# A transformer block on one Trainium2 core: edge counts by four 32-row windows, the gate's scaling taken out of the first expert product, two stores and two groups of transposes moved

## The diff under test

Each tile of 125 destinations has four windows (32, 32, 32 and 29 rows) instead of two, with units of 128 edges. A round is one unit of each window: four products side by side in four groups of 32 output rows. Nine rounds and a loop of rounds make one tile's counts. The source one-hots lie in a ring of four rounds and are made two chunks ahead; of every other round ScalarE makes the fourth. The destination one-hots of a tile are made at once. The loop's number of trips is one for all tiles. The rows of the first layer's scores are transposed, stored and loaded amid the second layer's h steps. ScalarE starts the stores of the attention's output, and the transposes mT of the merged tiles stand elsewhere. The first expert product takes z*w, split during the w2 steps, with a column for mean and bias; the factor 1/std and that column are applied as scale and bias when ScalarE reads the product, with a small operation ahead of each read. The first expert piece is split in two halves, and nine small products stand ahead of the first expert product.

```diff
-WIN = (64, 61)
-GROUPS = 3
-CHUNKS = 6
-SPAN = GROUPS * CHUNKS // 2
-ECW = 2 * EP + SPAN
+UNITS = 2 * EP
+NW = 4
+WIN = (32, 32, 32, 29)
+SPAN = 9
+CHUNKS = (SPAN + 1) // 2
+ROUNDS = [[r for r in (2 * c, 2 * c + 1) if r < SPAN] for c in range(CHUNKS)]
+ECW = 2 * UNITS + SPAN
+OH_RING = 4
+LOOK = 2
 AHEAD = 3
+WARM = (4, 5)
...
-    between = {(half, fo): (lambda: some_count(1)) for half in range(2) for fo in range(KC) if half or fo >= FIRST_CHUNK}
+    between = {(half, fo): (lambda: some_count(1)) for half in range(2) for fo in range(KC) if half}
...
+                if (layer, g, t) == (1, 0, 1):
+                    x_step("asT", 0)
...
-    x_step("asT")
+    x_step("asT", 1)
...
+    x_step("mT", 0)
     x_step("av", 4)
+    x_step("mT", 1)
     f_step("v", 5)
-    for t in range(3):
-        x_step("mT", t)
+    x_step("mT", 2)
...
-MAX_AFTER = {("mix", 0, 0): (0,), ("mix", 0, 1): (1,), ("mix", 1, 0): (2,), ("mix", 1, 1): (3,),
-             ("mzT", 0): (4, 5), ("mix", 2, 2): (6,), ("agg", 1): (7,),
+MAX_AFTER = {("mix", 0, 0): (0,), ("mix", 0, 1): (1,), ("mix", 1, 0): (2,), ("mix", 1, 1): (3, 4),
+             ("mzT", 0): (5,), ("mix", 2, 2): (6,), ("mix", 3, 2): (7,),
...
+            def store_as(part):
+                lo, hi = AS_HEADS[part]
+                wait_freed(pool, ("asT", part))
+                pool.dma_start(as_scr[lo:hi, :], row_t[0:hi - lo, :]).then_inc(row_stored, 16)
...
+                        if (layer, g, t) == (1, 0, 3):
+                            store_as(0)
+                        elif (layer, g, t) == (1, 0, 4):
+                            pool.wait_ge(row_stored, 16)
+                            load_as_row(0)
+                            load_as_row(1)
...
-                wait_freed(pool, ("av", hp))
-                pool.dma_start(o_scr[128 * hp:128 * hp + 128, :], o_fm[:, hp % 2, 0:N]).then_inc(o_stored[hp % 2], 16)
...
+                    for r in ROUNDS[c]:
+                        n = SPAN * j + r
+                        pe.wait_ge(round_made, n + 1)
+                        if r % 2 == 0:
+                            pe.wait_ge(round_made_act, CHUNKS * j + c + 1)
                         for c0, w in ((0, 512), (512, N - 512)):
-                            for d in range(2):
-                                ins = pe.matmul(ps[64 * d:64 * d + WIN[d], b + c0:b + c0 + w], oh_d[:, od + GROUPS * d, 0:WIN[d]],
-                                                oh_s[:, o + d, c0:c0 + w], start=(c == 0 and i == 0), stop=False,
+                            for d in range(NW):
+                                ins = pe.matmul(ps[32 * d:32 * d + WIN[d], b + c0:b + c0 + w], oh_d[:, j % 2, d, r, 0:WIN[d]],
+                                                oh_s[:, NW * (n % OH_RING) + d, c0:c0 + w], start=(r == 0), stop=False,
                                                 skip_group_check=True)
-                        if c == 0 and i == 0:
-                            ins.then_inc(oh_used[j], 2)
-                    ins.then_inc(chunk_used, 1)
+                            if r == 0 and c0 == 0:
+                                ins.then_inc(oh_used[j], 1)
+                        ins.then_inc(round_used, 1)
                 elif name == "count":
                     j, = args
                     b = pb0(job)
...
+                        pe.wait_ge(oh_ready[j], q + 1)
+                        for c0, w in ((0, 512), (512, N - 512)):
+                            for d in range(NW):
+                                ins = pe.matmul(ps[32 * d:32 * d + WIN[d], b + c0:b + c0 + w], oh2_d[:, d, 0:WIN[d]],
+                                                oh2_s[:, d, c0:c0 + w], start=False, stop=False, skip_group_check=True)
+                        ins.then_inc(oh_used[j], 1)
...
+            for gate, n in ((gl_rstd, WARM[0]), (gl_ready, WARM[1])):
+                pe.wait_ge(gate, 1)
+                for _ in range(n):
+                    pe.matmul(ps[:, 0:128], ident[:, :], ident[:, :], start=True, stop=True)
+
+            def first_ready(k):
+
+                if k == 0:
+                    pe.wait_ge(pad_split, 1)
+                    pe.wait_ge(first_lo, 1)
+                elif k == KC // 2:
+                    pe.wait_ge(w_lo_ready, MOE0 + 1)
+                for half in range(2):
+                    pe.wait_ge(zw_split[half], k + 1)
...
+            def make_last(m):
+
+                j, c = divmod(m, CHUNKS)
+                if m == 0:
+                    load_last(0)
+                n = SPAN * j + ROUNDS[c][0]
+                if m:
+                    act.wait_ge(round_made_act, m)
+                act.activation(oh_sq[:, :], iota[:, :], ACT.Square, bias=e_col[:, 0, bass.ds(last_first[j] + ROUNDS[c][0], 1)], scale=-1.0
+                               ).then_inc(sq_made, 1)
+                act.wait_ge(sq_made, m + 1)
+                if n >= OH_RING:
+                    act.wait_ge(round_used, n - OH_RING + 1)
+                act.activation(oh_s[:, NW * (n % OH_RING) + NW - 1, :], oh_sq[:, :], ACT.Relu, bias=1.0, scale=-1.0
+                               ).then_inc(round_made_act, 1)
+                if c == CHUNKS - 2 and j < NT - 1:
+                    load_last(j + 1)
...
+                elif name == "w2":
+                    fo, half = args
+                    c = slice(313 * half, 313 * half + 313 - half)
+                    if fo == half == 0:
+                        wait_filled(act, ("v", KC - 1))
+                    wait_freed(act, job)
+                    act.activation(f0_hi[:, fo, c], z_fm[:, fo, c], ACT.Copy, scale=bias_col[:, 36 + fo:37 + fo]).then_inc(zw_hi_ready, 1)
...
+                    wait_freed(act, job)
+                    act.activation(f0_hi[:, fo, c], z_fm[:, fo, c], ACT.Copy, scale=bias_col[:, 36 + fo:37 + fo]).then_inc(zw_hi_ready, 1)
                 elif name == "av":
                     hp, = args
                     wait_filled(act, job)
                     if hp >= 2:
                         act.wait_ge(o_stored[hp % 2], 16 * (hp // 2))
                     free(act.activation(two(o_fm[:, hp % 2, :]), halves(b), ACT.Copy), job)
+                    wait_freed(act, job)
+                    act.dma_start(o_scr[128 * hp:128 * hp + 128, :], o_fm[:, hp % 2, 0:N]).then_inc(o_stored[hp % 2], 16)
...
+                    act.wait_ge(gate_ready, 1)
                     e = act.value_load(gate_idx[0:1, 0:1], min_val=0, max_val=NE - 1)
                     act.wait_ge(first_loaded, 16 * NE)
                     slot_free(act, MOE0)
-                    act.activation(w_hi[:, MOE0 % RING, :], first_raw[:, bass.ds(e, 1), :], ACT.Copy).then_inc(w_hi_ready, 1)
+                    for h, signal in enumerate((first_hi, w_hi_ready)):
+                        part = slice(384 * h, 384 * h + 384)
+                        act.activation(w_hi[:, MOE0 % RING, part], first_raw[:, bass.ds(e, 1), part].rearrange("p a n -> p (a n)"), ACT.Copy
+                                       ).then_inc(signal, 1)
                     split[0] += 1
-                    y_hi_part(1)
-                    y_hi_part(2)
                     act.wait_ge(gate_e_in, 1)
                     act.activation(gate_row[0:1, 4 * NE:5 * NE], gate_row[0:1, 3 * NE:4 * NE], ACT.Exp).then_inc(gate_e, 1)
...
-                        b = fcb[:, bass.ds(QC * it + c, 1)]
+                        b = mix_t[:, c % 3:c % 3 + 1]
                         v = halves(1024 * p)
-                        act.activation(two(gel_x[:, c % 3, :]), v, ACT.Identity, bias=b)
-                        act.activation(two(gel_u[:, c % 3, :]), v, ACT.Square, bias=b).then_inc(freed[2 * p], 1)
+                        act.activation(b, ps[:, 1024 * p + 825:1024 * p + 826], ACT.Identity, bias=fcb[:, bass.ds(QC * it + c, 1)],
+                                       scale=gl[:, 18:19]).then_inc(g_b, 1)
+                        act.wait_ge(g_b, QC * it + (c + 1))
+                        act.activation(two(gel_x[:, c % 3, :]), v, ACT.Identity, bias=b, scale=gl[:, 18:19])
+                        act.activation(two(gel_u[:, c % 3, :]), v, ACT.Square, bias=b, scale=gl[:, 18:19]).then_inc(freed[2 * p], 1)
...
+            def make_chunk(m):
+
+                j, c = divmod(m, CHUNKS)
                 if c == 0:
-                    first.append([dve.value_load(bounds[j:j + 1, d:d + 1], min_val=0, max_val=EP - 1) for d in range(2)])
-                if n >= 2:
-                    dve.wait_ge(chunk_used, n - 1)
-                o = 2 * GROUPS * (n % 2)
-                s, unit = c % 2, GROUPS * (c // 2)
-                for d in range(2):
-                    dve.tensor_tensor(oh_d[:, o + GROUPS * d:o + GROUPS * d + GROUPS, :],
-                                      iota_d[:, 2 * j + d:2 * j + d + 1, :].broadcast_to([128, GROUPS, 64]),
-                                      e_col[:, 1, s, bass.ds(first[j][d] + unit, GROUPS)].to_broadcast([128, GROUPS, 64]),
-                                      ALU.is_equal)
```

(149 more changed lines are left out.)

168 lines of the change are left out of this document (73 added, 95 removed).

## The program it belongs to

```python
x1 = relu(xn @ W_ah + b_ah)
for W, a_s, a_d, b in layers:                      # three
    h = (x1 @ W).reshape(N, 4, 192)
    as_n, ad_n = (h * a_s).sum(-1), (h * a_d).sum(-1)
    e = leaky_relu(as_n[src] + ad_n[dst], 0.2)     # one value per edge
    p = exp(e - segment_max(e, dst)[dst])
    out = segment_sum(p / segment_sum(p, dst)[dst] * h[src], dst)
...
a = attention(xf)                                  # ends in a product with W2_w
y = (a + xf - mean) / sqrt(var + eps) * ln1_w + ln1_b   # mean and var over all values
gate = softmax(mean over rows of (y @ r_w + r_b)); vals, idx = top_k(gate, 2)
hmid = gelu(y @ fc_w[idx] + fc_b[idx]); m = sum of vals * (hmid @ proj_w[idx] + proj_b[idx])
```

## Where the time went without the edit

| what | value |
|---|---|
| time, median of 3 runs | 1243.4 us (1243.08 to 1244.96) |
| profiled execution, its own time | 1241.69 us |
| its span | 1239.8 us |
| granted TensorE clock, mean | 0.986 |
| PE busy | 1189.1 us (96%) |
| VectorE (DVE) busy | 752.0 us (61%) |
| ScalarE (ACT) busy | 492.3 us (40%) |
| GpSimd (POOL) busy | 163.3 us (13%) |
| share of PE in the chain that ended last | 76% |

### Profiler output for the unedited kernel

How to read it: one execution, slowest core, us unless ns; L and a number is a source line. 1 busy time by engine, 2 the same in 40 slices (tenths; PEclk the granted TensorE clock), 3 DMA queues, 4 the chain that set the end, 5 groups by cost and what they waited for, 6 DMA issues and landing times.

```text
span 1239.8 us, 20133 instructions
## 1 busy us (share of the span) xinstructions
PE 1189.1 (96%) x7847; PEld 1150.7 (93%) x7847; DVE 752.0 (61%) x1538; ACT 492.3 (40%) x761; POOL 163.3 (13%) x240
## 2 busy tenths in 40 slices
PE   7999999898999999999998889999999999999997
PEld 7887878898999999999997889999999999999996
DVE  6889884987697746375332577624652465236743
ACT  5421223267836746122123067413641364136510
POOL 3022322633211201013002010100000000000000
PEclk9999999899999999999999989999999999999998
DMA  6324434654642523632223352222222222222211
GB/s 158 115 72 120 104 86 126 184 166 103 135 124 75 134 63 110 174 97 83 77 71 130 103 140 84 70 77 77 77 77 77 77 77 77 77 70 71 70 33 62
DMA packets 142411, 121.06 MB, mean 98 GB/s; under 512 B 12208, under 2 KB 133172, under 8 KB 142322
## 3 DMA queue, kind: packets, MB, share of 16 engines
q1 hardware_dynamic: 125980, 79.60, 22.6%
q0 software_dynamic: 16016, 39.86, 12.1%
q10 hardware_dynamic: 326, 0.37, 0.2%
HBM read 106.74 MB, written 12.93 MB: 97 GB/s over the span
## 4 chain that ended last, share of the span: by engine, by line
PE 76%; DVE 10%; ACT 3%; DMA 3%; issue 3%; POOL 2%; DVEq 1%; SPq 0%; ACTq 0%; POOLq 0%
PE ps L930 48%; PE ps L941 18%; PE ps L1033 6%; PE ps L1067 1%; DVE w_lo L1510 1%; DVE oh_s L1631 1%; DVE junk L1587 1%; DMA o_scr<-o_fm 1%; DVE prob L1568 1%; PE ps L953 1%; DVE junk L1770 1%; PE ps L1127 1%; DMA as_row<-as_scr 1%; DVE stats L1527 0%; DMA rows<-mz_scr 0%
## 5 line engine op out<-in xcount | busy, mean ns | idle before, releaser
L930 PE MATMUL ps<-f_hi,w_hi 128*128 128x314 f32 x1008 | 246.1, 314 | 8.6 <-DVE w_lo L1901 5.8
L930 PE MATMUL ps<-f_hi,w_lo 128*128 128x314 f32 x1008 | 241.8, 310 | 0.0
L930 PE MATMUL ps<-f_lo,w_hi 128*128 128x314 f32 x1008 | 241.6, 309 | 0.0
L1510 DVE TENSOR_TENSOR w_lo<-w_raw,w_hi 128x768 fp32r<-128x768 f32 x185 | 177.9, 987 | 35.2 <-ACT w_hi L1253 34.8
L941 PE MATMUL ps<-w_hi,f_hi 128*125 128x384 f32 x540 | 186.0, 344 | 2.8 <-issue 1.6
L930 PEld LDWEIGHTS ps<-f_hi,w_hi 128*128 128x128 f32 x1008 | 174.7, 192 | 12.3 <-issue 10.0
L941 PE MATMUL ps<-w_lo,f_hi 128*125 128x384 f32 x540 | 182.3, 338 | 0.0
L941 PE MATMUL ps<-w_hi,f_lo 128*125 128x384 f32 x540 | 182.2, 337 | 0.0
L930 PEld LDWEIGHTS ps<-f_lo,w_hi 128*128 128x128 f32 x1008 | 174.1, 192 | 0.0
L930 PEld LDWEIGHTS ps<-f_hi,w_lo 128*128 128x128 f32 x1008 | 173.3, 191 | 0.0
L1463 ACT ACTIVATE w_hi<-w_raw 128x768 fp32r<-128x768 f32 x90 | 73.6, 840 | 167.8 <-PE ps L930 167.8
(11 more groups left out here) (257 smaller groups left out, 1527.2 us busy)
## 6 DMA issues: line engine op xcount, KB each, us to landing
w_raw<-in_L_ffn_proj_w_dram SPq DMA_DIRECT2D x48, 384.0 KB, 3.4
w_raw<-in_L_ffn_fc_w_dram SPq DMA_DIRECT2D x47, 384.0 KB, 3.7
w_raw<-in_L_ffn_W_w_dram SPq DMA_DIRECT2D x24, 384.0 KB, 4.1
rows<-mz_scr POOLq DMA_DIRECT2D x24, 312.5 KB, 5.5
w_raw<-in_L_gnn_W_dram SPq DMA_DIRECT2D x18, 384.0 KB, 3.9
w_raw<-in_L_mix_w_qkv_dram SPq DMA_DIRECT2D x18, 384.0 KB, 6.8
w_raw<-in_L_gnn_W_out_dram SPq DMA_DIRECT2D x18, 384.0 KB, 4.5
h_scr<-h_st POOLq DMA_DIRECT2D x30, 188.5 KB, 5.2
```

The source lines that it names most:

```text
L930: ins = pe.matmul(ps[:, b + o:b + o + HT], w, x[:, k, c0:c0 + HT], start=(k == 0 and i == 0), stop=(k == nk - 1 and i == 2))
L1510: return dve.tensor_tensor(w_lo[:, n_slot, :], w_raw[:, n_raw, :], w_hi[:, n_slot, :].bitcast(F32), ALU.subtract)
```

## A guess before measuring

The prediction took TensorE to bound the kernel nearly everywhere, with VectorE close behind in the counts. Savings of 12 + 1.5 + 3 + 5 = 21.5 us gave 1222 us, range 1211 to 1233 us.

## On the chip

Change in run time: -0.59%.

The changed kernel takes 1235.94 us (median of 4 runs, 1235.07 to 1237.18) where the kernel before took 1243.24 us: a ratio of 0.9941, 95% interval 0.9927 to 0.9954. It is faster by 7.3 us; 21.5 us were predicted. The profiled execution has a span of 1235.4 us (1237.18 us by its own time).

What follows compares the result with a forecast made beforehand.

Steps and rivals of the forecast that it cites:

- the sum: Whole kernel: savings of 12 + 1.5 + 3 + 5 = 21.5 us, so 1222 us.
- Counts: Stage of the counts: 50 four-window sets at 0.38 us, 12 us fewer; one-hots made further ahead save 1.5 us.
- Score rows: Where the heads start: first layer's rows already in place, 3 us back from TensorE waits (4.0, 2.9 us) and clock 0.91.
- Gate: First expert product: 2 us back of the 5.8 us wait for its first piece, 3 us of the clock's cost.
- Merged tiles and stores: Moved mT steps of the merged tiles and moved stores: put at zero.
- The strongest way to a slower kernel: Counts sets take 0.62 us, VectorE delays TensorE 8 us, mT steps wait, gate's gain gone: 1250 us; slower had chance 0.04.

## Review

### Why the prediction was right in its direction and wrong in its size

The prediction was 1222 us, 1211 to 1233 us; the kernel took 1235.94 us, above that range (1243.24 us before). Faster was right, and the size was a third of the forecast.

The main cause is a step that the prediction did not price. The change also moves the transposes of the second layer's maxima rows behind the third head's aggregation. ScalarE then copies them 13 us later, GpSimd stands 27.5 us in front of their store, and the rows that are loaded from it reach ScalarE late, which stands still for 9.8 us: TensorE waits 7.3 and 2.7 us, and the lead over the kernel before falls from 12.9 to 1.3 us. With this one step put back the changed kernel took 1223.31 us instead of 1235.94 us; with this one step moved in the kernel before, that took 1255.02 us instead of 1243.57 us. So it costs 11.5 to 12.6 us. The 1223.31 us lie 1.3 us from the forecast, and that nearness is partly luck, since other terms were off in both directions, as told below.

The step that failed is the sum. It was "12 + 1.5 + 3 + 5", with only the moved transposes of the merged tiles and the stores put at zero; the moved transposes of the maxima rows were in no term, nor were the new places of two head maxima, which the diff shows. The way of the maxima rows (transposes, ScalarE's copy, store, load, softmax) had little room, and the trace of before could show it: GpSimd issued the store at 300.71 us and the loads at 306.71 us, and ScalarE used the rows at 316.05 us, 9.3 us after the loads. In the changed kernel it took 8.5 us from the loads (305.17 us) to the use (313.66 us), with ScalarE waiting. From these two, an estimate: about 1 us of room for a copy that came 13 us late.

Counts (12 us from four groups side by side, and 1.5 us from fewer waits for one-hots): right in total, 13.1 us at the end of the h steps, and in the mechanism of the first part. The four groups do run together. The chain of waits has a chunk of two rounds as

```profile
45.99 0.65 PE ps L1102 x16
```

which is 0.65 us for two rounds, so 0.325 us for a round; two groups took 0.31 us for half as much (0.93 us for a chunk of three such sets), and 0.38 us was assumed. Fifty rounds are then 16 us, 15 fewer than the 31 of before, where 12 fewer were forecast. The waits went the other way: at the loop of rounds TensorE waits 7.0 us for one-hots, where the kernel before waited 3.8 us for oh_s and 0.7 us at its loop, so 2.5 us were lost and not 1.5 won. That the total came so near is luck: two misses of 3 and 4 us cancelled. The Trainium skill, TensorEngine Tiling (Array Packing), section "Theoretical Speedup", gives a tiling factor of 4 for a dimension of up to 32 and 2 for up to 64. Going from the one to the other, this trace shows a gain of 1.9 times (0.62 us against 0.325 us for the same work), near the 2 between the factors.

Score rows (3 us from having the first layer's rows in place when the heads start): missed. They did come early: VectorE starts the first maximum at 192.69 us, 5.0 us after the last mask, where it took 11.6 us before (200.75 to 212.31 us, 6.5 of it waiting for the row), and the 2.9 us that TensorE waited for the maxima (mz) are gone. But the change also takes the fifth head's maximum ahead of the product t_fm, and TensorE waits 4.4 us there, so the lead went from 13.1 to 12.2 us (at 245.55 us of the kernel before) instead of growing. With only the two moved maxima (the fifth and the eighth head's) back where the kernel before has them the kernel took 1232.16 us, TensorE waited 0.4 us there, and the lead grew by 5.6 us over the same stretch, from 14.8 to 20.4 us; it did not keep all of that. One of the two waits that the term was read from stands elsewhere: the 4.0 us for t_fm do not come where the heads start but behind the third head's products, as TensorE's timeline of the kernel before shows.

```profile
292.40 1.29 PE L953 MATMUL ps<-ident,g_tm 125*128 125x125 f32 x10 [4.00 <-DVE t_fm L1785]
```

Gate (5 us from the wait for the first expert piece and from the clock): the way was right and the size somewhat high, 3.5 us from the last w2 step to the second expert product and 4.9 us to the end of the span. In the traces of the three variants that change nothing here it was 2.4 to 2.8 us and 3.0 to 3.3 us. The wait of 5.8 us for the first expert piece is gone, and the granted clock around the gate rose from 0.91 to 0.97. The nine small products have a part in it: without them, both times with the maxima rows' transposes put back, the kernel took 1225.99 us instead of 1223.31 us, and the stage itself 1.5 us longer.

Merged tiles and stores (put at zero): open. The changed kernel lost 1.0 us between the last qk step (618.82 us before, 0.65 us ahead) and the first w2 step (0.4 us behind), where TensorE's wait for m_tm grew from 1.7 to 2.3 us. With the maxima rows' transposes put back, and the same tiles and stores, the trace shows 1.3 us won over this stretch and a wait of 1.5 us.

The strongest way to a slower kernel that the prediction named (groups that do not run together, moved tiles that wait) did not come about. What took most of the gain was the one reordering outside the forecast, and it is worth more than any term but the counts.

### What to carry to other kernels

When several engines walk one list of steps, moving one small step moves it in each one's program. Follow its product to the last reader: here the transposes of 8 rows, a copy of 0.67 us and a store of 19.5 KB decided 11.5 to 12.6 us, since the next head's softmax reads what was stored. The engine that stores and loads it kept its own order, and stood 27.5 us in front of the store with later loads behind. Price each reordering of the diff, those its title does not name above all, and ask of each: what does each engine do between the old place and the new?

A gain at one stage shows up at the end only if every later stage keeps it; comparing the same matmul in both traces finds the place of the loss at once.

### What the runs showed of the hardware

Four column groups of 32 cost hardly more than two of 64: 0.325 us for a set of eight matmuls (four of 512 and four of 113 columns) where two sets follow each other, against 0.31 us for a set of four.

In the kernel before TensorE's granted clock was 0.84 from 706 to 712 us, where it waited 1.5 us, and 0.50 from 712 to 718 us, most of which it spent in a wait of 5.8 us. Nine small products in this gap, which took 3.6 us in the changed kernel and 4.2 us with the maxima rows' transposes put back, were worth 1.5 us of the first expert product there, which started no later for them (8.6 us behind the last w2 matmul with and without them).
